# Graph layers on one core: high-part terms of each product first, each half behind its own wait

**Profile.** How to read it: one execution, slowest core, us unless ns; L and a number is a source line. 1 busy time by engine, 2 the same in 40 slices (tenths; PEclk the granted TensorE clock), 3 DMA queues, 4 the chain that set the end, 5 groups by cost and what they waited for, 6 DMA issues and landing times.

```text
span 1239.0 us, 21237 instructions
## 1 busy us (share of the span) xinstructions
PE 1217.4 (98%) x7454; PEld 1089.1 (88%) x7454; DVE 1008.9 (81%) x2220; ACT 660.2 (53%) x1179; POOL 221.1 (18%) x447
## 2 busy tenths in 40 slices
PE   8899999999999999999999999999999999999997
PEld 7789899888988989899898998889889898988896
DVE  6669788897978969788797878979789697885898
ACT  5445555555645555555555555556455555554442
POOL 1003022020211202112030210202111031220122
PEclk9999999999999999999999999999999999999999
DMA  6021220302113031130302213022130311200001
GB/s 204 18 68 35 56 82 25 100 10 68 68 34 102 0 91 45 39 97 0 102 34 67 69 31 102 3 68 68 34 102 0 98 37 43 92 1 34 1 2 35
DMA packets 105021, 66.93 MB, mean 54 GB/s; under 512 B 65690, under 2 KB 98468, under 8 KB 104996
## 3 DMA queue, kind: packets, MB, share of 16 engines
q1 hardware_dynamic: 104784, 66.08, 18.0%
q0 software_dynamic: 192, 0.52, 0.2%
q10 hardware_dynamic: 20, 0.01, 0.0%
HBM read 35.13 MB, written 23.07 MB: 47 GB/s over the span
## 4 chain that ended last, share of the span: by engine, by line
PE 86%; DVE 7%; POOL 4%; issue 2%; ACT 0%; DVEq 0%; POOLq 0%; ACTq 0%
PE b_ps L510 44%; PE f_ps L510 39%; POOL b_rstd L425 2%; DVE normed L1616 2%; POOL b_var_eps L423 1%; PE f_ps L636 1%; DVE b_ps L1637 1%; DVE b_a_lo L1642 1%; PE b_ps L683 1%; DVE f_cand L1499 1%; DVE b_stats L1600 1%; DVE b_moments L1607 1%; DVE f_stats L1600 0%; PE f_ps L974 0%; DVE hf_feat L1616 0%
## 5 line engine op out<-in xcount | busy, mean ns | idle before, releaser
L423 POOL TENSOR_TENSOR b_var_eps<-b_moments,eps 128x2 f32<-128x2 f32 x120 | 40.0, 333 | 960.2 <-DVE b_moments L1607 960.2
L425 POOL TENSOR_TENSOR b_rstd<-b_var_eps,neg_half 128x2 f32<-128x2 f32 x120 | 93.5, 779 | 9.4
L1025 ACT ACTIVATE f_gate<-f_ps,bias_r 128x512 f32<-128x512 f32 x66 | 45.4, 690 | 84.0 <-PE f_ps L510 84.0
L985 ACT ACTIVATE b_a_hi<-normed 128x512 fp32r<-128x512 f32 x60 | 37.8, 630 | 87.1 <-DVE normed L1616 86.9
L1037 ACT ACTIVATE f_cand<-f_ps,bias_c 128x512 f32<-128x512 f32 x66 | 45.3, 686 | 65.2 <-PE f_ps L510 65.2
L510 PE MATMUL f_ps<-adjT_hi,hf_node_hi 128*128 128x256 f32 x264 | 75.7, 287 | 1.8 <-DVE hb_node_lo L1536 1.1
L510 PE MATMUL f_ps<-adjT_lo,hf_node_hi 128*128 128x256 f32 x264 | 75.3, 285 | 0.0
L510 PE MATMUL f_ps<-adjT_hi,hf_node_lo 128*128 128x256 f32 x264 | 75.2, 285 | 0.0
L1483 DVE TENSOR_TENSOR f_gate<-f_gate,hf_feat 128x512 f32<-128x512 f32 x66 | 45.6, 691 | 33.0 <-ACT f_gate L1025 31.3
L985 ACT ACTIVATE b_rh_hi<-b_ps 128x512 fp32r<-128x512 f32 x90 | 53.3, 593 | 32.8 <-PE b_ps L510 32.8
L1642 DVE TENSOR_TENSOR b_rh_lo<-b_ps,b_rh_hi 128x512 fp32r<-128x512 f32 x90 | 61.0, 678 | 6.2 <-ACT b_rh_hi L985 6.1
(11 more groups left out here) (340 smaller groups left out, 4676.3 us busy)
## 6 DMA issues: line engine op xcount, KB each, us to landing
x_front<-in_x SPq DMA_DIRECT2D x16, 512.0 KB, 4.0
x_blocks<-in_x SPq DMA_DIRECT2D x60, 128.0 KB, 3.0
input_t<-hf_feat SPq DMA_DIRECT2D x15, 512.0 KB, 2.9
turn_sum<-normed SPq DMA_DIRECT2D x14, 512.0 KB, 2.7
result<-turn_sum SPq DMA_DIRECT2D x56, 128.0 KB, 2.8
turn_f<-f_gate SPq DMA_DIRECT2D x14, 512.0 KB, 2.7
f_z<-turn_f SPq DMA_DIRECT2D x56, 128.0 KB, 2.8
out<-result SPq DMA_DIRECT2D x14, 512.0 KB, 3.2
```

The source lines that it names most:

```text
L423: pool.tensor_tensor(Y.var_eps[:, g], Y.moments[:, g, :, 1], eps[:], ALU.add).then_inc(Y.s_var, 1)
L425: pool.tensor_tensor(Y.rstd[:, g], Y.var_eps[:, g], neg_half[:], ALU.pow).then_inc(Y.s_rstd, 1)
L985: return act.activation(dst, src, ACT.Copy)
L1025: act.activation(L.gate[:, k], L.ps0[:, k], ACT.Sigmoid, bias=bias_r[:, k:k + 1]).then_inc(L.s_r, 1)
```

**Starting point.**

| | before |
|---|---|
| time, median of 3 runs (lowest to highest) | 1241.26 us (1241.08 to 1241.66) |
| profiled execution: its time / its span | 1240.86 us / 1239.0 us |
| TensorE (PE) busy | 1217.4 us, 98%, 7454 matmuls |
| weight loads (PEld) busy | 1089.1 us, 88% |
| VectorE (DVE) busy | 1008.9 us, 81% |
| ScalarE (ACT) busy | 660.2 us, 53% |
| GpSimd (POOL) busy | 221.1 us, 18% |
| mean granted clock of TensorE | 0.997 |
| chain that ended last | PE 86%, DVE 7%, POOL 4%, issue 2% |

**Reference program.**

```python
h = x                                        # layer 1, three steps
for _ in range(3):
    a = einsum('nm,bmd->bnd', adj, h);  av = concatenate([a, a], -1)
    z = sigmoid(av @ w3.T + b3 + h @ u3.T + bu3)
    r = sigmoid(av @ w4.T + b4 + h @ u3.T + bu3)
    hv = tanh(av @ w5.T + b5 + (r * h) @ u5.T + bu5)
    h = (1 - z) * h + z * hv
x = layernorm(x + h)
q, k, v = x @ Wq.T, x @ Wk.T, x @ Wv.T       # layer 2
rel = adj.T * (q @ k.T);  rel = rel / norm(rel, axis=2, keepdims=True)
x = layernorm(x + rel @ v)
x = layernorm(x + (adj @ x) @ weight2 + bias2)            # layer 3
x = layernorm(x + norm_adj @ (x @ weight3) + bias3)       # layer 4
```

**Patch.** The three terms of a product are no longer issued by `product` in most places. For both c the terms with the activation's high half come first, those with its low half last, and each c or each graph g waits for the semaphore of its own half. The number of matmuls is the same. `relate` reorders its terms behind its old wait. `update` and `candidate_mixed` keep `product`. In start and finish some calls of `mix` wait first for all low halves (`turned=True`). The helpers, and one function of each kind (the others are changed alike):

```diff
+            def matmul(bank, s, m, start=False, stop=False):
+                return pe.matmul(bank, s, m, start=start, stop=stop, skip_group_check=True)
+
+            def weights_by_high(bank, weights, acts, c, start=False):
+                (wh, wl), (high, _) = weights[c], acts[c]
+                matmul(bank, wh, high, start)
+                return matmul(bank, wl, high)
+
+            def weights_by_low(bank, weights, acts, c, stop=False):
+                return matmul(bank, weights[c][0], acts[c][1], stop=stop)
+
+            def high_by_weights(bank, acts, weights, c, start=False):
+                (high, _), (wh, wl) = acts[c], weights[c]
+                matmul(bank, high, wh, start)
+                return matmul(bank, high, wl)
+
+            def low_by_weights(bank, acts, weights, c, stop=False):
+                return matmul(bank, acts[c][1], weights[c][0], stop=stop)
+
...
-            def mix(L, n, k, pair=None):
+            def mix(L, n, k, pair=None, turned=False):
 
                 S = L.state
-                pe.wait_ge(S.s_node_lo, upto(n))
+                if turned:
+                    pe.wait_ge(S.s_node_lo, upto(n, k))
                 if L is back and later(n):
                     pe.wait_ge(main.s_ax_lo, conv(n - 1, 1, k))
                 if pair is not None and later(pair):
                     pe.wait_ge(state_b.s_node_lo, upto(pair - 1, k))
                 if not later(n):
                     pe.wait_ge(s_prep_lo, 8 if L is back else 1)
+                banks = [L.ps1[:, k, g * N:(g + 1) * N] for g in range(G)]
+                nodes = [graph_columns(S.node_hi, S.node_lo, g, k) for g in range(G)]
                 for g in range(G):
-                    last = product(L.ps1[:, k, g * N:(g + 1) * N],
-                                   graph_columns(S.node_hi, S.node_lo, g, k), whole(adjT))
+                    pe.wait_ge(S.s_node_hi, upto(n, g))
+                    for c in range(C):
+                        high_by_weights(banks[g], nodes[g], whole(adjT), c, start=g == 0 and c == 0)
+                for g in range(G):
+                    pe.wait_ge(S.s_node_lo, upto(n, g))
+                    for c in range(C):
+                        last = low_by_weights(banks[g], nodes[g], whole(adjT), c, stop=c == C - 1)
                 last.then_inc(L.s_mixed, 1)
...
             def base(L, n, k, pair=None):
...
-                pe.wait_ge(S.s_feat_lo, upto(n))
                 if L is back and later(n):
                     pe.wait_ge(main.s_out_sum, upto(n - 1, k))
                 elif L is back:
                     pe.wait_ge(s_prep_lo, 9)
                 elif not later(n):
                     pe.wait_ge(s_prep_lo, 2)
-                product(L.ps0[:, k], columns(u3T, k),
-                        [(S.feat_hi[:, c], S.feat_lo[:, c]) for c in range(C)], stop=False).then_inc(L.s_base, 1)
+                feats = [(S.feat_hi[:, c], S.feat_lo[:, c]) for c in range(C)]
+                for c in range(C):
+                    pe.wait_ge(S.s_feat_hi, upto(n, c))
+                    weights_by_high(L.ps0[:, k], columns(u3T, k), feats, c, start=c == 0)
+                for c in range(C):
+                    pe.wait_ge(S.s_feat_lo, upto(n, c))
+                    last = weights_by_low(L.ps0[:, k], columns(u3T, k), feats, c)
+                last.then_inc(L.s_base, 1)
...
             def keys(Y, q, g):
 
-                pe.wait_ge(Y.s_sum_lo, upto(q))
-                for k in range(C):
-                    last = product(Y.ps0[:, g, k * N:(k + 1) * N], columns(wqk, k), sum_whole(Y, g))
+                banks = [Y.ps0[:, g, k * N:(k + 1) * N] for k in range(C)]
+                for c in range(C):
+                    pe.wait_ge(Y.s_sum_hi, upto(q, c))
+                    for k in range(C):
+                        weights_by_high(banks[k], columns(wqk, k), sum_whole(Y, g), c, start=c == 0 and k == 0)
+                for c in range(C):
+                    pe.wait_ge(Y.s_sum_lo, upto(q, c))
+                    for k in range(C):
+                        last = weights_by_low(banks[k], columns(wqk, k), sum_whole(Y, g), c, stop=c == C - 1)
                 last.then_inc(Y.s_y, 1)
...
             def attend(Y, q, g):
+                banks = [Y.ps0[:, g, c * D:(c + 1) * D] for c in range(C)]
+                relation = [graph_columns(Y.rel_hi, Y.rel_lo, g, c) for c in range(C)]
+                value = graph_whole(Y.v_hi, Y.v_lo, g)
                 pe.wait_ge(Y.s_v_lo, upto(q, g))
+                pe.wait_ge(Y.s_rel_hi, upto(q, g))
+                for c in range(C):
+                    for k in range(C):
+                        high_by_weights(banks[c], relation[c], value, k, start=c == 0 and k == 0)
                 pe.wait_ge(Y.s_rel_lo, upto(q, g))
                 for c in range(C):
-                    last = product(Y.ps0[:, g, c * D:(c + 1) * D], graph_columns(Y.rel_hi, Y.rel_lo, g, c),
-                                   graph_whole(Y.v_hi, Y.v_lo, g), start=c == 0)
+                    for k in range(C):
+                        last = low_by_weights(banks[c], relation[c], value, k, stop=k == C - 1)
                 last.then_inc(Y.s_attended, 1)
...
             def convolve(Y, q, j, g):
                 pe.wait_ge(Y.s_filled, conv(q, j, g))
-                pe.wait_ge(Y.s_ax_lo, conv(q, j, g))
                 if not later(q):
                     pe.wait_ge(s_prep_lo, 10 + j)
-                for c in range(C):
-                    last = product(Y.ps0[:, g, c * D:(c + 1) * D], graph_columns(Y.y_hi, Y.y_lo, g, c),
-                                   whole((w2s, w3s)[j]), start=False)
+                banks = [Y.ps0[:, g, c * D:(c + 1) * D] for c in range(C)]
+                nodes = [graph_columns(Y.y_hi, Y.y_lo, g, c) for c in range(C)]
+                weights = whole((w2s, w3s)[j])
+                pe.wait_ge(Y.s_ax_hi, conv(q, j, g))
+                for c in range(C):
+                    for k in range(C):
+                        high_by_weights(banks[c], nodes[c], weights, k)
+                pe.wait_ge(Y.s_ax_lo, conv(q, j, g))
+                for c in range(C):
+                    for k in range(C):
+                        last = low_by_weights(banks[c], nodes[c], weights, k, stop=k == C - 1)
                 last.then_inc(Y.s_conv, 1)
...
-                    mix(front, 2 * LAST + 1, k)
+                    mix(front, 2 * LAST + 1, k, turned=True)
```

More of the change, by code:

```diff
@@ L602, in reset @@
             def reset(L, n, k):
-                pe.wait_ge(L.s_a_lo, upto(n))
                 if L is front and not later(n):
                     pe.wait_ge(s_prep_lo, 3)
-                product(L.ps0[:, k], columns(w4T, k), mixed(L), start=False).then_inc(L.s_reset, 1)
+                for c in range(C):
+                    pe.wait_ge(L.s_a_hi, upto(n, c))
+                    weights_by_high(L.ps0[:, k], columns(w4T, k), mixed(L), c)
+                for c in range(C):
+                    pe.wait_ge(L.s_a_lo, upto(n, c))
+                    last = weights_by_low(L.ps0[:, k], columns(w4T, k), mixed(L), c, stop=c == C - 1)
+                last.then_inc(L.s_reset, 1)
             def update(L, n, k):
@@ L624, in candidate_reset @@
             def candidate_reset(L, n, k):
-                pe.wait_ge(L.s_rh_lo, upto(n))
                 if L is front and not later(n):
                     pe.wait_ge(s_prep_lo, 6)
-                product(L.ps1[:, k], columns(u5T, k), [(L.rh_hi[:, c], L.rh_lo[:, c]) for c in range(C)],
-                        start=False).then_inc(L.s_cand, 1)
+                rh = [(L.rh_hi[:, c], L.rh_lo[:, c]) for c in range(C)]
+                for c in range(C):
+                    pe.wait_ge(L.s_rh_hi, upto(n, c))
+                    weights_by_high(L.ps1[:, k], columns(u5T, k), rh, c)
+                for c in range(C):
+                    pe.wait_ge(L.s_rh_lo, upto(n, c))
+                    last = weights_by_low(L.ps1[:, k], columns(u5T, k), rh, c, stop=c == C - 1)
+                last.then_inc(L.s_cand, 1)
             def turn(ps1, g, feat, done):
@@ L660, in keys @@
+                for c in range(C):
+                    pe.wait_ge(Y.s_sum_lo, upto(q, c))
+                    for k in range(C):
+                        last = weights_by_low(banks[k], columns(wqk, k), sum_whole(Y, g), c, stop=c == C - 1)
                 last.then_inc(Y.s_y, 1)
             def values(Y, q, g, ending=False):
-                pe.wait_ge(Y.s_sum_lo, upto(q))
                 if ending:
                     pe.wait_ge(Y.s_first_normed, upto(q, g))
-                for c in range(C):
-                    last = product(Y.ps1[:, g, c * D:(c + 1) * D], sum_columns(Y, g, c), whole(wvT))
+                banks = [Y.ps1[:, g, c * D:(c + 1) * D] for c in range(C)]
@@ L668, in values @@
+                for k in range(C):
+                    pe.wait_ge(Y.s_sum_hi, upto(q, k))
+                    for c in range(C):
```

(42 more changed lines are left out.)

**After the run.** Run time stayed within half a per cent, down by 0.29%.

| | before | after |
|---|---|---|
| median of 18 runs each (lowest to highest) | 1241.00 us (1239.44 to 1242.40) | 1236.61 us (1235.92 to 1239.69) |
| ratio, 95% interval | | 0.9971 (0.9964 to 0.9977) |
| profiled execution: its time / its span | 1240.86 / 1239.0 us | 1236.37 / 1234.5 us |
| TensorE busy | 1217.4 us | 1214.8 us |
| TensorE granted clock, mean | 0.997 | 0.999 |

What follows compares the result with a forecast made beforehand. TensorE was taken as the bound, busy 1217.4 of 1239.0 us. About 7 us from the loop and 2 us from start and finish gave 1232 us; 1.5 us for added waits made it 1233.5 us, range 1226 to 1250 us.

Steps and rivals of the forecast that it cites:

- What bounds the kernel: Whole kernel: TensorE is the bound, busy for 1217.4 of 1239.0 us; only its standing before products with high half ready is winnable.
- thirteen passes give about 7 us: Loop: starting on the high half closes gaps of 0.23 and 0.32 us, about 0.55 us a pass, in thirteen passes.
- Start and finish: Before and after the loop: waits on low halves are longer but fewer there, counted as 2 us won.
- The added waits: Loop: some 94 more waits a pass, those already met seeming free; 1.5 us allowed in all.
- a sequencer that falls behind: TensorE in the loop: 20 ns exposed per added wait costs 24 us, giving 1256 us; a slower kernel had chance 0.22.

**Why the prediction was wrong in its size.**

**What bounds the kernel: right, and not enough.** The prediction took TensorE for the bound, busy for 1217.4 of 1239.0 us, and counted as gain the time in which it stands before a product whose high half is ready. It found 0.55 us of such time in a pass of the loop, from start intervals of 0.35 and 0.55 us where 0.12 and 0.23 are usual. These intervals closed, and with the slower restarts behind them they freed 0.71 us.

**The step that failed is the term "thirteen passes give about 7 us".** It took what a closed gap frees as won for the whole pass, and put the next wait for VectorE at nothing. The loop won 1.0 us. The main cause of the measured outcome is that VectorE works almost without a gap through the end of the pass and hands its results over no earlier than before. The state for the next step (hb_feat) was ready 12.99 us after the first matmul of the first convolution in both kernels, and the kernel before reached the transposes that need it only 0.40 us later. The low half (hb_node_lo) that the next mixing product waits for was ready after 15.39 us in both, only 0.30 us ahead of that product before. Moved ahead, TensorE waits at both places (0.37 us more before the transposes, 0.13 us before the mixing, and 0.15 us in slower restarts), so that 0.64 of the 0.71 us go back and a pass takes 75.04 instead of 75.10 us. This was shown, not only argued. With three VectorE subtractions cut to 16 columns the changed kernel took 1229.93 us and 74.39 us a pass, the whole 0.71 us; the kernel before with the same cut took 1240.60 us and 75.10 us a pass, nothing. With those subtractions in another order and none left out, a pass of the changed kernel took 75.00 us: the wait moved to a low half that came later in VectorE's order.

VectorE's work is not all of those 12.99 us. It also waits in them 0.47 us for b_rh_hi of ScalarE and 0.18 and 0.58 us for b_rstd of GpSimd, in both kernels. Whether a shorter way through GpSimd would bring the state earlier too was not tested.

The timeline of the kernel before had the warning: VectorE, busy at 81% on the mean, is near 100% in that stretch, from 424.17 us on. The Trainium skill, Perfetto Trace Analysis, Optimization Strategy, says that the most-contended engine can change between regimes of a kernel; the trace of the changed kernel agrees for the 8 us of a pass from 421.35 us on, where VectorE has no gap over 0.2 us and TensorE waits for it twice.

**Start and finish: 2 us predicted, about 2 us measured.** With the new products there alone the kernel took 1237.44 us, ratio 0.9978 (0.9969 to 0.9988), about 2.7 us less than before. By the matmul starts of the trace the start gave 2.6 us, of which about 1.5 us are the clock's, and the finish 1.0 us; without the clock this makes 2.1 us. In the profiled execution with the new products in start and finish alone, which had the stretch of lower clock as the kernel before had, the last matmul starts 2.1 us earlier. This term was a rough guess and came out right by luck, and it is most of what the change is worth. With the new products in the loop alone the kernel took 1239.71 us, ratio 0.9995 (0.9986 to 1.0005).

**The added waits: 1.5 us allowed, none measured.** The prediction priced the 94 more waits in each pass at 1.5 us in all, and named as its strongest rival a sequencer that falls behind (20 ns for each, 1256 us). Of the 48 groups of products in a pass, 41 took the same time to 0.001 us in both kernels, among them five mixings with waits two to four matmuls apart (1.440 us each) and the base products with a wait before each low term (2.747 and 2.748 us for two). So a wait that is already met cost TensorE nothing that these traces show. The Trainium skill, TensorE: Matmul & The Clock Gate, Architectural detail, gives TensorE an instruction queue 64 deep; no run here measures that depth.

So the term for the loop was seven times too large, and the one for the waits, 1.5 us too large the other way, made up for little of it.

**What to carry to other kernels.**

Before a gap on the busiest engine is counted as won, follow that engine to the next place where it needs another engine's result, and read there how long that result had been ready. As long as the other engine's result comes no earlier, the smallest such slack in the pass caps the gain: here 0.40 us at the transposes and 0.30 us at the next mixing, of which some 0.06 us were left, since TensorE starts 0.14 us after the result is ready and loses 0.09 us in a slower restart. A busy share of 81% says little of it; the timeline of the second engine in that stretch does. Where two engines meet with little slack, test an edit on either side together with one on the other: here the loop's new products alone gave 0.05%, the lighter VectorE alone nothing, and both together, by the length of a pass, 13 x 0.71 = 9.2 us, 0.7%.

**What the runs showed of the hardware.**

The granted clock of TensorE fell in the start of some executions and not of others, whatever the kernel: to 0.57 on the mean between 54 and 58 us in the profiled execution of the kernel before, after TensorE had been idle for about half of the 4 us from 50 us on. What TensorE did before doesn't tell the two cases apart: the changed kernel and the one with VectorE's loop order altered have the same start, and TensorE was busy for 1.90 of the 4 us from 50 us on in both; the first kept 1.00, the second fell to 0.57 between 54 and 58 us. In that stretch matmuls of 256 columns started 0.21 us apart instead of 0.12, and it cost about 1.5 us: these last two executions differ by 1.48 us at the matmul where it ends. This is a third of the 4.7 us by which the profiled executions of the kernel before and of the changed kernel differ, so a comparison of single executions at the level of 0.1% should look at the clock of the start first.
